# A graph network kernel: the preparation reordered by the landing of the ids, and the output layer moved into the last diffusion step

**Profile.** The page is one execution under the profiler, slowest core; times in us unless marked ns, Lnnn a source line. Parts: engine busy times, 40 slices in busy tenths (PEclk is TensorE's granted clock), DMA queues, the critical chain, the costliest instruction groups (busy, mean ns, idle before and its releaser), DMA issues. The chain is left out here.

```text
span 1794.0 us, 30065 instructions
## 1 busy us (share of the span) xinstructions
PE 1693.9 (94%) x8738; PEld 1059.4 (59%) x8738; DVE 919.8 (51%) x1847; ACT 866.7 (48%) x1692; POOL 565.1 (32%) x524
## 2 busy tenths in 40 slices
PE   2599999999999998896999999999999999999987
PEld 1477777777777776774666654444444444444444
DVE  5388888888888888455666642222222222221121
ACT  2478888888888884455566642222222222220010
POOL 3577777777777772532000000000000000000000
PEclk8699999999999998997999999999999999999989
DMA  6444444444444450101000000000000000000002
GB/s 151 122 122 118 118 119 118 118 117 117 117 117 117 117 140 4 27 24 38 1 1 1 1 1 1 1 0 1 0 1 1 0 1 1 0 1 0 1 8 72
DMA packets 74053, 90.27 MB, mean 50 GB/s; under 512 B 16438, under 2 KB 59643, under 8 KB 73961
## 3 DMA queue, kind: packets, MB, share of 16 engines
q0 software_dynamic: 22304, 58.80, 11.7%
q1 hardware_dynamic: 50792, 29.46, 6.6%
q10 hardware_dynamic: 874, 0.95, 0.2%
HBM read 79.55 MB, written 10.03 MB: 50 GB/s over the span
## 5 line engine op out<-in xcount | busy, mean ns | idle before, releaser
L1140 PE MATMUL ps_term<-term,counts 125*128 125x512 f16 x3750 | 880.8, 382 | 0.0
L1140 PEld LDWEIGHTS ps_term<-term,counts 125*128 125x128 fp8e4 x3750 | 367.8, 98 | 444.2 <-issue 2.5
L600 POOL DMA_INDIRECT hg<-h_nodes,src_of x440 | 479.2, 1089 | 143.7 <-issue 133.5
L625 PE MATMUL psG<-w,hid 128*128 128x256 f32 x1760 | 428.3, 386 | 0.0
L625 PEld LDWEIGHTS psG<-w,hid 128*128 128x128 f32 x1760 | 317.8, 190 | 72.3 <-ACT psG L662 33.1
L1239 DVE SCALAR_TENSOR_TENSOR val<-ps_term,inv_deg,low_sum 125x256 f32<-125x256 f32 x150 | 72.6, 484 | 501.1 <-ACT low_sum L1192 501.1
L1192 ACT ACTIVATE low_sum<-ps_term,inv_deg 125x256 f32<-125x256 f32 x150 | 71.0, 473 | 392.0 <-PE ps_term L1140 392.0
L706 DVE TENSOR_TENSOR sums<-sums,psA 125x257 f32 x440 | 184.9, 420 | 47.2 <-DVE sums L706 46.5
L1150 PE MATMUL ps_count<-hot_key,hot_part 128*128 128x125 f16 x625 | 168.6, 277 | 8.2 <-DVE hot_key L1231 6.9
L733 DVE SCALAR_TENSOR_TENSOR msg<-gate,hg 128x1024 f32<-128x1024 f32 x110 | 134.8, 1226 | 61.4 <-ACT gate L688 61.4
L674 ACT ACTIVATE msg_hi<-msg 128x1024 f16<-128x1024 f32 x110 | 116.7, 1061 | 92.8 <-DVE msg L733 92.8
(11 more groups left out here) (218 smaller groups left out, 1183.7 us busy)
## 6 DMA issues: line engine op xcount, KB each, us to landing
rT<-in_edge_attr_columns SPq DMA_DIRECT2D x440, 32.0 KB
hg<-h_nodes,src_of POOLq DMA_INDIRECT x440
x<-in_x SPq DMA_DIRECT2D x5, 560.0 KB
h_nodes<-h SPq DMA_DIRECT2D x5, 560.0 KB
out<-x SPq DMA_DIRECT2D x5, 560.0 KB
y_nodes<-acc SPq DMA_DIRECT2D x12, 224.0 KB
u<-in_L_gnn_U SPq DMA_DIRECT2D x1, 512.0 KB
x<-in_x SPq DMA_DIRECT2D x5, 65.0 KB
```

Source lines behind the costliest of these rows:

```text
L600: pool.indirect_dma_start(out=hg[:, n % DEEP, j % NW, :], out_offset=None, in_=h_dram[:, :], in_offset=bass.IndirectOffsetOnAxis(ap=t.src_ ...
L625: last = nc.tensor.matmul(psG[:, j, :], hid[:, g.slot, j % 2, m, j // 2 * WIN:(j // 2 + 1) * WIN], w2[:, m, :], start=False, stop=(j % 2 = ...
L1140: return nc.tensor.matmul(ps[b % SL][:, 0:2 * D], pe_at, term[n][:, k, :], start=(k == 0), stop=(k == NT - 1))
```

**Old kernel.**

- time, median of 3 runs: 1798.37 us (1797.6 to 1800.95)
- profiled execution: its own time: 1795.76 us
- profiled execution: span: 1794.0 us
- PE busy (TensorE): 1693.9 us (94%)
- DVE busy (VectorE): 919.8 us (51%)
- ACT busy (ScalarE): 866.7 us (48%)
- POOL busy (GpSimd): 565.1 us (32%)
- granted TensorE clock, mean: 0.971

**Computes.**

```python
h = jnp.maximum(_layernorm(x, axis=-1), 0.0)
x = x + _L0_gnn_ref(h, edge_index, edge_attr_64, ...)   # gathers h[src], sums by dst
h = jnp.maximum(_layernorm(x, axis=-1), 0.0)
x = x + _L1_gnn_ref(h, src, dst, ...)

def _L1_gnn_ref(h, src, dst, W_in, b_in, W_out, b_out):
    x = jax.nn.silu(h @ W_in.T + b_in)
    out = term = x
    for i in range(1, 7):                               # K_STEPS = 6
        term = segment_sum(term[src], dst) * inv_deg[:, None] / float(i)
        out = out + term
    return out @ W_out.T + b_out
```

**Modification.** In the preparation, VectorE and TensorE no longer wait at their start for the tables that GpSimd makes (`made`, 13) but only ahead of the first use of them; the clearing of `sums` goes from GpSimd's preparation to VectorE at the start of the edge stage; the test of the order of the ids (`fell`, `falls`) comes right after the one-hot tiles; and the normalization is split into `measure` and `finish`, all of it behind the histogram's result. In the diffusion, the last step is unrolled on ScalarE and VectorE, and behind tile n's 25 matmuls TensorE transposes `acc` of tile n-1 and multiplies tile n-2 by `Wout`; GpSimd adds the bias of the output to `x1` in advance, and the output goes to DRAM in six parcels while the step goes on. The branch for crowded graphs gets an output layer of its own, and `node_output` goes.

```diff
@@ preparation: gpsimd
-            pool.memset(t.sums[:, :, :], 0.0)
@@ preparation: tensor
-            pe.wait_ge(made, 13)
-
             for b in range(NT):
                 pe.wait_ge(hot_made, b + 2)
...
             last.then_inc(histogram, 1)
+            pe.wait_ge(made, 13)
@@ preparation: scalar
-                if c == 2:
+                if c == 0:
                     act.wait_ge(rows_set, 1)
@@ preparation: vector
-            def normalize(c):
+            def measure(c):
...
                 v.reciprocal(nmr[:, at], var[:, at]).then_inc(var_ready, 1)
+
+            def finish(c):
+                at = slice(c * XC, (c + 1) * XC)
                 dve.wait_ge(std_ready, c + 1)
...
             dve.wait_ge(ids_in, 16)
-            dve.wait_ge(made, 13)
...
-            normalize(0)
+            dve.wait_ge(next_in, 32)
+            link(v.tensor_tensor(fell[:, :], after[:, :], here[:, :], ALU.is_lt))
+            v.tensor_reduce(falls[:, :], fell[:, :], AX.X, ALU.add).then_inc(falls_ready, 1)
             dve.wait_ge(histogram, 1)
...
             dve.wait_ge(ends_set, 1)
+            dve.wait_ge(made, 13)
...
             v.tensor_copy(t.row_at[0:IDW, :], at).then_inc(rows_at, 1)
-            normalize(1)
-            dve.wait_ge(next_in, 32)
-            link(v.tensor_tensor(fell[:, :], after[:, :], here[:, :], ALU.is_lt))
-            v.tensor_reduce(falls[:, :], fell[:, :], AX.X, ALU.add).then_inc(falls_ready, 1)
-            normalize(2)
-            normalize(3)
-            normalize(4)
+            measure(0)
+            measure(1)
+            finish(0)
             dve.wait_ge(rows_set, 1)
...
+            finish(1)
+            for c in range(2, CHUNKS):
+                measure(c)
+                if c > 2:
+                    finish(c - 1)
+            finish(CHUNKS - 1)
@@ edge_messages: vector
             link(v.memset(msg_hi[:, :, :, D:D + 1], MSG_SCALE))
+            link(v.memset(t.sums[:, :, :], 0.0))
@@ diffusion
+        result = term[0].bitcast(FP32)
+        bo_all = sb("bo_all", [128, D], FP32)
+        dT = hot_part[:, :, :, :].rearrange("p r c j -> p (r c j)")[:, 0:8 * P].bitcast(FP32).rearrange("p (s m c) -> p s m c", s=2, m=2)
...
+        psD = ps_count[0][:, :].rearrange("p (s m c) -> p s m c", s=2, m=2)
+        psO = ps_count[1][:, :].rearrange("p (s d) -> p s d", s=2)
+        LAST = (NSTEPS - 1) * NT
+        PARCELS = ((0, 5), (5, 10), (10, 15), (15, 20), (20, 24), (24, NT))
@@ diffusion: gpsimd
+            pool.wait_ge(w_out, 32)
+            pool.tensor_tensor(t.x1[:, :, :], t.x1[:, :, :], bo_all[0:P, :].rearrange("p (o d) -> p o d", o=1).to_broadcast([P, NT, D]),
+                               ALU.add).then_inc(x1_ready, 1)
+
+        @block.sync
+        def _(sp):
+            sp.dma_start(t.wo[:, :, :], Wout.rearrange("(m p) n -> p m n", p=128)).then_inc(w_out, 16)
+            sp.dma_start(bo_all[:, :], bout.partition_broadcast(128)).then_inc(w_out, 16)
+            for a, b in PARCELS:
+                sp.wait_ge(result_ready, b)
+                move(sp, out.rearrange("(n p) d -> p n d", p=P)[:, a:b, :], result[:, a:b, :], stored)
+            sp.wait_ge(stored, LAND * len(PARCELS))
@@ diffusion: tensor, step
                     last.then_inc(product, 1)
+                    if at == LAST:
+                        turn_out(n - 1)
+                        multiply_out(n - 2)
+
+            def turn_out(n):
+                if n >= 0:
+                    pe.wait_ge(acc_ready, LAST + n + 1)
+                    if n > 0:
+                        pe.wait_ge(copied3, n)
+                    for m in range(2):
+                        last = nc.tensor.transpose(psD[:, n % 2, m, 0:P], acc[:, n, m * 128:(m + 1) * 128], t.ident[0:P, 0:P])
+                    last.then_inc(turned3, 1)
+
+            def multiply_out(n):
+                if n >= 0:
+                    if n == 0:
+                        pe.wait_ge(w_out, 32)
+                    pe.wait_ge(copied3, n + 1)
+                    if n > 0:
+                        pe.wait_ge(result_ready, n)
+                    for m in range(2):
+                        last = nc.tensor.matmul(psO[0:P, n % 2, :], dT[:, n % 2, m, :], t.wo[:, m, :], start=(m == 0), stop=(m == 1))
+                    last.then_inc(out_done, 1)
 
             for i in range(1, NSTEPS):
                 step(i % 2, i * NT)
+            turn_out(NT - 1)
+            multiply_out(NT - 2)
+            multiply_out(NT - 1)
@@ diffusion: scalar (later() now runs the steps up to the last but one)
             later(act, do)
+            for n in range(NT + 1):
+                if n < NT:
+                    lower(NSTEPS - 1, slice(n, n + 1), n % SL, LAST + n)
+                if n > 0:
+                    act.wait_ge(turned3, n)
+                    if n > 2:
+                        act.wait_ge(out_done, n - 2)
+                    nc.scalar.activation(dT[:, (n - 1) % 2, :, :], psD[:, (n - 1) % 2, :, 0:P], ACT.Copy, scale=t.scale[:, 1:2]).then_inc(copied3, 1)
@@ diffusion: vector
             later(dve, do)
-            dve.wait_ge(acc_ready, NSTEPS * NT)
+            for n in range(NT + 2):
+                if n < NT:
+                    value(NSTEPS - 1, slice(n, n + 1), n % SL, LAST + n)
+                    residue(NSTEPS - 1, slice(n, n + 1), n % SL, LAST + n)
+                if n == 2:
+                    dve.wait_ge(x1_ready, 1)
+                    dve.wait_ge(term_ready, LAST)
+                if n > 1:
+                    dve.wait_ge(out_done, n - 1)
+                    v.tensor_tensor(result[:, n - 2, :], t.x1[:, n - 2, :], psO[0:P, (n - 2) % 2, :], ALU.add).then_inc(result_ready, 1)
```

More of the change, by code:

```diff
@@ L1085, in _, with diffusion @@
             dve.wait_ge(low_ready, NP)
-def diffusion(nc, t):
+def diffusion(nc, t, Wout, bout, out):
     with ExitStack() as ctx:
@@ L1107, in diffusion @@
         ps_count = [ctx.enter_context(nc.psum_tensor(f"ps_count{i}", [128, 512], FP32)) for i in range(2)]
+        result = term[0].bitcast(FP32)
+        bo_all = sb("bo_all", [128, D], FP32)
+        dT = hot_part[:, :, :, :].rearrange("p r c j -> p (r c j)")[:, 0:8 * P].bitcast(FP32).rearrange("p (s m c) -> p s m c", s=2, m=2)
+        w_out, x1_ready, turned3, copied3, out_done, result_ready, stored = (
+            sem("r_" + n) for n in ("w_out", "x1_ready", "turned", "copied", "out_done", "result_ready", "stored"))
+        psD = ps_count[0][:, :].rearrange("p (s m c) -> p s m c", s=2, m=2)
+        psO = ps_count[1][:, :].rearrange("p (s d) -> p s d", s=2)
+        LAST = (NSTEPS - 1) * NT
+        PARCELS = ((0, 5), (5, 10), (10, 15), (15, 20), (20, 24), (24, NT))
         names = ["product", "low_ready", "val_ready", "high_ready", "rest_ready", "term_ready", "acc_ready",
@@ L1117, in later @@
         def later(eng, do):
-            for i in range(1, NSTEPS):
+            for i in range(1, NSTEPS - 1):
                 at = i * NT
@@ L1214, in do @@
                 lower(i, tile, g.slot, g.n + at)
-                if i < NSTEPS - 1:
-                    upper(i, tile, g.slot, g.n + at)
-                    remainder(i, tile, g.slot, g.n + at)
+                upper(i, tile, g.slot, g.n + at)
+                remainder(i, tile, g.slot, g.n + at)
             later(act, do)
+            for n in range(NT + 1):
[6 more added lines that the diff above has]
+                    nc.scalar.activation(dT[:, (n - 1) % 2, :, :], psD[:, (n - 1) % 2, :, 0:P], ACT.Copy, scale=t.scale[:, 1:2]).then_inc(copied3, 1)
         @block.vector
@@ L1277, in _, with gathered_diffusion @@
             later(dve, do)
-            dve.wait_ge(acc_ready, NSTEPS * NT)
-def gathered_diffusion(nc, t, y_dram, term_dram, ids_dram):
+            for n in range(NT + 2):
[8 more added lines that the diff above has]
+                    v.tensor_tensor(result[:, n - 2, :], t.x1[:, n - 2, :], psO[0:P, (n - 2) % 2, :], ALU.add).then_inc(result_ready, 1)
+def gathered_diffusion(nc, t, y_dram, term_dram, ids_dram, out):
     with ExitStack() as ctx:
@@ L1293, in gathered_diffusion @@
         ps = [ctx.enter_context(nc.psum_tensor(f"ps_gather{i}", [128, 512], FP32)) for i in range(2)]
+        acc_c = t.acc[:, :, :].rearrange("p (c n) d -> p c n d", n=CH)
+        x1_c = t.x1[:, :, :].rearrange("p (c n) d -> p c n d", n=CH)
+        dT = sb("dT_all", [128, 2, 2 * CH * P], FP32)
+        psT = ctx.enter_context(nc.psum_tensor("psT3", [128, 3, 512], FP32))
+        psO = ctx.enter_context(nc.psum_tensor("psO", [128, 3, 512], FP32))
+        out_c = lambda c: out.rearrange("(c n p) d -> c p n d", n=CH, p=P)[c]
+        turned_, copied, out_done, res_ready, out_stored = (
+            sem("o_" + n) for n in ("turned", "copied", "out_done", "res_ready", "stored"))
         names = ["chain", "acc_in", "ids_ready", "hot_ready", "product", "added", "term_ready", "stored", "passed"]
@@ L1320, in _ @@
                 sp.wait_ge(stored, 16 * NSTEPS)
+                for c in range(NCHUNK):
```

(40 more changed lines are left out.)

**Outcome.** New time over old: 0.9835, so faster.

The changed kernel took 1769.85 us, median of four runs (1760.88 to 1778.52), beside 1799.66 us for the kernel before (1797.6 to 1802.05): 30 us less, ratio 0.9835, 95% interval 0.9808 to 0.9863. Its runs lie 18 us apart, those of before 4 us. The profiled execution took 1765.77 us and has a span of 1764.0 us, against 1794.0 us before.

The account below looks back on a forecast made before the run. The prediction took TensorE as the limit in the last diffusion step but not at the kernel's two ends; 11 us saved in the preparation and 13 us in the tail made 24 us, 1774 us, with 1858 us as the strongest slower case.

Parts of the forecast that it names:

- The tail: From the last diffusion matmul to the kernel's end: 49 us forecast against 61.5 us before, 13 us saved.
- 1.49 us of TensorE for each tile: Output layer inside the last diffusion step: products 1.13 us, transposes about 0.26 us, switch about 0.1 us; 34 us for 23 tiles.
- What lies behind the last diffusion product: End of kernel: last tile's chain about 6 us, a store and the end 4.4 us, the untaken branch about 4.5 us.
- The bias products: Output layer: the bias matmuls go, with the start of a stage and waits between chunks; no separate size given.
- smaller risk: At a step's boundary in the diffusion: an addition on GpSimd slows VectorE; no size or chance given.
- The preparation: Start of the kernel, up to the edge stage: last h ready at about 38 us, 11 us saved.
- without the wait the window starts come at 19 us: Preparation: without VectorE's wait for GpSimd's tables, window starts come at about 19 us instead of 33.1 us.
- the last h is ready at 38 us: Preparation: five normalization chunks behind the window starts, some 18.5 us with row numbers, end at about 38 us.
- GpSimd's late start: Preparation before the change: VectorE stands still until 13.63 us for GpSimd's tables; no change of GpSimd's start was forecast.
- The other side: Last diffusion step: small fp32 matmuls bring TensorE to half clock for half the step, adding some 84 us, 1858 us; no chance given.
- The late landing of the ids: Preparation: smaller risk that the ids land later than the estimated about 6 us; no cost or chance given.

**Why the prediction was right about the time and wrong in its terms.**

**The main cause of the 30 us is the output layer's place.** The output layer, transposes and products for 25 tiles in a stage of its own behind the last diffusion step, was put between the diffusion products of that step and lost its bias products. From the last diffusion product to the end passed 61.5 us before and 13.2 us after, and the step up to that product grew by 24.0 us: 24.3 us gained, of the 30.0 us between the two traces. The other 5.6 us were gained ahead of the diffusion. With the output layer's change alone the kernel took 1776.26 us, 23.6 us less than before; in its trace 24.5 us are gained at this end and 4.9 us ahead of the diffusion, and 12.5 us are lost in a wait between the first two steps. Two experiments split the 24.3 us. The kernel before without its 25 bias products, and so without the output bias, was 11.3 us faster; in its trace 10.1 us less passed behind the last diffusion product. The changed kernel with the layer moved back behind the step, but still in the same stage, had 51.5 us behind the last diffusion product, 14.3 us more than the changed kernel pays inside and behind the step together: that is what is gained by hiding the round trip of each tile (transpose, copy, product, sum) behind 5.4 us of other products. Losing the stage of its own brought the first output product 12 us nearer to the last diffusion product (13.6 us to 1.3 us), but behind the step this is used up by the open round trips: a tile took 1.71 us there, and 1.26 us in the chunks of five without bias products.

**The tail: right in kind, mis-sized by 11 us.** The prediction saved 13 us at the end; the traces show 24.3 us. Its wrong term was 1.49 us of TensorE for each tile, 34 us over 23 tiles; measured were 1.08 us, 24.0 us over the step. The 1.49 us were made of 1.13 us from the first to the last product of a tile, 0.26 us of transposes (from the 1.28 us of the ten of a later chunk, at the granted clock of 1.00; the first chunk's line, 2.32 us for ten, would give 0.46 us) and 0.1 us for each switch. But that 1.13 us is a duration from the first start to the last end. The next group starts before the last end: in the changed kernel the transposes of a tile start at 1718.24 us, its products at 1718.45 us, and the next diffusion products at 1719.32 us, which is 0.21 us and 0.87 us, with no gap for a switch. What lies behind the last diffusion product was priced at 14.9 us and took 13.2 us.

**The bias products: named, not priced.** The prediction said only that they go. In the trace of the kernel before, the next tile's products start 0.25 us behind a bias product; leaving the bias products out of that kernel made the chunks of five tiles 2.0 us shorter, 0.40 us for each. So the 0.25 us is not its whole price.

**The wait between the first two steps: seen as a smaller risk, left out of the sum.** The prediction named an addition on GpSimd that slows VectorE at a step's boundary, and gave it no price. The addition of the output bias takes 13.9 us there, and the VectorE instruction with both inputs in SBUF that it meets is held for as long. The Trainium skill's page "SBUF — State Buffer", in "Who interferes with whom", says that a VectorE instruction with two SBUF inputs contends with a GpSimd instruction that reads SBUF, and that the ports they share are an exclusive lock. The trace agrees, 13.94 us beside 13.91 us.

In the changed kernel's trace the addition met a sum that no product waited for. With the output layer's change alone, and also with the layer moved behind the step, it met the residue of the last tile, and TensorE waited 10.3 us; some 12 us went. The addition began 0.08 us behind the start of that residue in the first case and 0.50 us ahead of it in the other two, so less than a microsecond decides. With the addition started in the middle of the second step, and nothing else changed, the kernel took 1762.6 us and its five runs lay within 4 us, where the changed kernel's four lay within 18 us. So the measured 1769.85 us is probably a median over executions with and without the wait. This is not shown: the only traced execution of the changed kernel, 1765.77 us, had none.

**The preparation: 11 us forecast, 8.9 us at the first edge products, and with a second cause that the prediction did not see.** The step "without the wait the window starts come at 19 us" was right, 18.1 us. The step "the last h is ready at 38 us" was not: 40.8 us. The prediction gave the way from the window starts to it 18.5 us, and it took 22.7 us. In the trace the new order of measuring and finishing lets ScalarE wait 2.35 us for VectorE and VectorE 2.56 us for ScalarE; no run tried another order. And the prediction took GpSimd's late start as given. It is not: the kernel before ends with a reduction over the partitions on GpSimd, and its tables came at 10.2 us; programs that end with an addition behind the reduction had them at 1.1 us.

Either cause is enough for most of the gain. The new preparation alone, with the late start, began its edge products at 57.4 us instead of 65.3 us and was 7.8 us faster. The kernel before with one addition of 0.18 us behind its reduction, and no change of the preparation, began them at 56.9 us and was 9.1 us faster. The two gains don't add: with both, the edge products began at 56.4 us. So beside the early start, which the output layer's change brings with it, the new preparation gave 0.5 us to 1.6 us there (the old one had 56.9 us with the small addition and 58.0 us with the output layer's change alone).

**The other side: no trace of it.** The strongest way to a slower kernel was TensorE at its half clock in the last step. The granted clock was 1.00 over the whole step, the 2.4 GHz level, and TensorE was busy without a gap. The late landing of the ids did not come either: the first cast, which waits for them, began at 4.9 us.

**The sum.** 24 us were forecast and 30 us measured. That the total came so close is in part luck, because the errors offset each other: the tail was priced 11 us too low, the preparation 2 us too high at the edge products (3 us more of it do not show where the diffusion begins), and the wait of about 12 us, seen in the traces of two of the variants, was in no sum.

**What to carry to other kernels.**

A pipeline's stage that costs little work and long round trips belongs between the products of the stage ahead of it, where its round trips are hidden; price it by the period at which its groups follow each other, not by the span of one group. A long GpSimd instruction that reads SBUF can hold a VectorE instruction with two inputs in SBUF for as long as it lasts, 13.9 us here, so start it where the consumers have work ahead for longer than it lasts, not at a step's boundary. And where a kernel's first instructions start late without a cause in them, look at what the engine did last.

**What the runs showed of the hardware that was not expected.**

The last instruction of GpSimd decided when its first tables came at the start of an execution: 10.15 to 10.19 us in the three traces of programs that end with the reduction over the partitions, 1.12 us in the five that end with an addition behind it. One addition of 0.18 us, with the clearing of its two columns ahead of the reduction, was enough. Inside a program the addition comes 6.7 to 7.4 us after the record of the reduction in the four traces in which it follows at once, a time for which the profile shows no cause. The GPSIMD Engine Reference of the Trainium skill says in "2.1 Instruction dispatch" that the first call of a freshly loaded kernel pays about 6 us for loading its code, with no visible instruction. That would fit the 6.7 to 7.4 us, though they are longer, and it would make the 9.7 us at the start a loading that the addition moves to a place where nothing waits; that it is code that is loaded there, and that it stays from one execution to the next, is argued, not shown, while the dependence on the last instruction is shown.

A VectorE instruction held by GpSimd stands in the trace as a long instruction, not as a wait: 13.94 us for a sum that takes 0.42 us elsewhere. A mean over its group would hide it.
